# Graph network on one core: two and three early scatter tiles, the run-end mask moved into the norm, attributes turned four edges at a time

**Trace summary.** One profiled execution on the slowest core, in us unless ns is written; L12 is line 12 of the kernel. 1 busy time (PEld: TensorE's weight loads), 2 busy tenths in 40 slices (PEclk: granted clock), 3 DMA queues, 4 the chain that ended last, 5 costly groups with the idle time before them and its releaser, 6 DMA issues.

```text
span 3747.4 us, 58511 instructions
## 1 busy us (share of the span) xinstructions
PE 2796.6 (75%) x16380; PEld 1807.4 (48%) x16380; DVE 2670.3 (71%) x6911; ACT 2305.2 (62%) x4901; POOL 1905.5 (51%) x1583
## 2 busy tenths in 40 slices
PE   2004999877777777777898777888888877858887
PEld 2003666643433333433444355555555555547776
DVE  3003888677777777777899787788777777756776
ACT  2003999766656656666677665555555555539998
POOL 2772000166666656666400178888888888870000
PEclk9556999988888888988899898888788888879999
DMA  4213677423322323332222255555555555559998
GB/s 144 74 53 117 249 251 251 181 95 100 102 96 96 104 89 98 116 100 95 91 83 84 94 106 116 111 111 117 109 114 111 112 116 108 115 104 412 424 423 360
DMA packets 266476, 546.16 MB, mean 146 GB/s; under 512 B 82627, under 2 KB 159069, under 8 KB 228671
## 3 DMA queue, kind: packets, MB, share of 16 engines
q1 hardware_dynamic: 172287, 447.60, 34.5%
q0 software_dynamic: 94080, 97.34, 13.5%
HBM read 317.77 MB, written 235.91 MB: 148 GB/s over the span
## 4 chain that ended last, share of the span: by engine, by line
issue 21%; PE 20%; ACT 17%; DVE 12%; another core or an unknown queue 11%; POOL 11%; DMA 5%; SPq 2%; POOLq 0%; ACTq 0%; DVEq 0%
POOL sum_dram L588 6%; ACT d_n L990 6%; POOL x_dram L576 4%; PE bank L1177 3%; PE bank L1359 3%; ACT a_nd L1009 2%; PE bank L1256 2%; PE bank L1261 2%; DMA sum_dram<-b_sum,b_at 2%; PE bank L1211 2%; DVE f_ssp_out L941 2%; ACT turned L987 2%; ACT a_ns L1009 1%; PE bank L1328 1%
## 5 line engine op out<-in xcount | busy, mean ns | idle before, releaser
L588 POOL DMA_INDIRECT sum_dram<-b_sum,b_at x392 | 647.3, 1651 | 136.6 <-issue 106.8
L541 POOL DMA_INDIRECT a_xs<-in_x,index x392 | 392.8, 1002 | 600.0 <-ACT a_ns L1009 416.3
L546 POOL DMA_INDIRECT a_xd<-in_x,index x392 | 415.1, 1059 | 327.6 <-DVE a_base L810 182.8
L576 POOL DMA_INDIRECT x_dram<-b_xo,sidx x294 | 341.3, 1161 | 103.1 <-issue 90.9
L1211 PE MATMUL bank<-wl,turned 128*128 128x128 f32 x1568 | 238.0, 297 | 159.9 <-ACT turned L987 78.5
L1328 PE MATMUL bank<-b_rows,b_same 128*128 128x128 bf16 x4704 | 318.2, 230 | 23.2 <-issue 21.0
L712 DVE TENSOR_TENSOR d_x<-bank,d_x 128x512 f32<-128x512 f32 x196 | 134.0, 683 | 271.4 <-remote 212.1
L1328 PEld LDWEIGHTS bank<-b_rows,b_same 128*128 128x128 bf16 x4704 | 293.9, 104 | 31.5 <-issue 31.3
L1211 PEld LDWEIGHTS bank<-wl,turned 128*128 128x128 f32 x1568 | 199.4, 199 | 219.6 <-ACT turned L987 143.4
L987 ACT ACTIVATE turned<-bank 128x512 f32<-128x512 f32 x196 | 115.0, 587 | 282.1 <-remote 210.9
L990 ACT ACTIVATE d_n<-d_x,stat_d_shift,stat_d_rstd 128x128 f32<-128x128 f32 x686 | 283.9, 487 | 0.2 <-DVE stat_d_shift L624 0.2
(11 more groups left out here) (175 smaller groups left out, 7305.0 us busy)
## 6 DMA issues: line engine op xcount, KB each, us to landing
d_x<-in_x SPq DMA_DIRECT2D x49, 1024.0 KB, 6.8
x_dram<-d_x SPq DMA_DIRECT2D x49, 1024.0 KB
d_x<-x_dram SPq DMA_DIRECT2D x49, 1024.0 KB, 12.6
out<-d_x SPq DMA_DIRECT2D x49, 1024.0 KB, 8.8
sum_dram<-zero SPq DMA_DIRECT2D x48, 1024.0 KB
d_n<-sum_dram SPq DMA_DIRECT2D x25, 1024.0 KB, 10.5
x_end_dram<-a_x SPq DMA_DIRECT2D x98, 256.0 KB
b_x<-x_end_dram SPq DMA_DIRECT2D x98, 256.0 KB
```

The lines of the kernel that those rows point to most:

```text
L541: pool.indirect_dma_start(a_xs[i][:, j * F:(j + 1) * F], None, x, column(t, j)).then_inc(gathered[t % GSEM], 16)
L546: pool.indirect_dma_start(a_xd[i][:, j * F:(j + 1) * F], None, x, column(t, TILES + j)).then_inc(gathered[t % GSEM], 16)
L576: pool.indirect_dma_start(x1_dram, bass.IndirectOffsetOnAxis(ap=sidx[s][:, j:j + 1], axis=0), b_xo[s][:, j * F:(j + 1) * F], None, bounds_ ...
L588: pool.indirect_dma_start(sum_dram, bass.IndirectOffsetOnAxis(ap=b_at[s][:, j:j + 1], axis=0), b_sum[s][:, j * F:(j + 1) * F], None, compu ...
```

**Timings so far.**

- median of 3 runs: 3750.74 us (3749.33 to 3754.92)
- the profiled execution: 3749.37 us, span 3747.4 us
- TensorE matmul busy: 2796.6 us, 75%
- VectorE busy: 2670.3 us, 71%
- ScalarE busy: 2305.2 us, 62%
- GpSimd busy: 1905.5 us, 51%
- granted TensorE clock, mean: 0.86

**Reference program.**

```python
h = relu(layernorm(x));  x = x + attention(h, src, dst)
h = relu(layernorm(x));  x = x + message(h, edge_attr, edge_weight, src, dst)

# message(x, f_ij, rcut_ij, idx_i=src, idx_j=dst)
h = x @ W_in2f
Wij = (ssp(f_ij @ Wf1 + bf1) @ Wf2 + bf2) * rcut_ij[:, None]
agg = segment_sum(h[idx_j] * Wij, idx_i)
out = ssp(agg @ Wo1 + bo1) @ Wo2 + bo2       # ssp(x) = softplus(x) - log 2
```

**Modification.**

`EARLY` becomes a pair: chunks of even number scatter two tiles early, odd ones three, so two or one remain for the message stage. The gathers, formerly done at the front of each step for a chunk 24 ahead, are split into source and destination halves and spread over all 98 steps, each step beginning with its early scatters.

In the message stage the run-end flag (kept as `ends` in the setup and loaded by a small DMA, `b_end`) multiplies the normalisation's scale and shift, so rows that do not end a run become zero before the matmul. The multiply on the 512-wide result (`b_neg`) is gone and the scan reads the matmul's bank directly. `lower`, the triangle that is multiplied into `b_before`, is bf16 instead of f32. The attributes of four edges lie side by side in 32-column fields of one tile, padded once with the ones for the bias and zeros; one 128x128 transpose replaces four of 20 columns, one 128x128 copy replaces the strided 20x512 copy, and the first filter matmul is four matmuls with copies of `Wf1` that are zero outside one field. The attribute load reads rows of 20 numbers, four per partition, where it read 80 numbers in a piece. Some setup tiles share space with later stages.

```diff
-EARLY = 1
+EARLY = (2, 3)
@@ sync, message stage
+                sp.dma_start(b_end[s][:, :], ends[:, bass.ds(TILES * (NC - 1 - t), TILES)]).then_inc(b_end_ld[s], 16)
...
-                sp.dma_start(b_fa[s][:, :], attr_dram[bass.ds((NC - 1 - t) * C, C), :].rearrange("(p j) r -> p (j r)", p=P)).then_inc(b_fa_ld[s], 16)
+                sp.dma_start(b_fa[s][:, :].rearrange("p (j r) -> p j r", j=TILES)[:, :, 0:RBF],
+                             attr_dram[bass.ds((NC - 1 - t) * C, C), :].rearrange("(j p) r -> p j r", p=P)).then_inc(b_fa_ld[s], 16)
@@ gpsimd, attention stage (gathers is split into gather_src and gather_dst)
+            def spread(src, dst, scatter):
+                halves = [(f, t) for t in range(DEPTH, NC) for f in (src, dst)]
+                done = 0
+                for t in range(NC):
+                    scatter(t)
+                    until = min(len(halves), max(-(-len(halves) * (t + 1) // NC), 2 * (t + 6 - DEPTH)))
+                    for f, g in halves[done:until]:
+                        f(g)
+                    done = max(done, until)
...
-                for j in range(EARLY):
+                for j in range(EARLY[s]):
...
-            for t in range(NC + 2):
-                if t + DEPTH < NC:
-                    gathers(t + DEPTH)
-                if t >= 2:
-                    early_scatters(t - 2)
+            spread(gather_src, gather_dst, early_scatters)
@@ gpsimd, message stage
-                for j in range(EARLY, TILES):
+                for j in range(EARLY[1 - s], TILES):
@@ vector
-                dve.tensor_tensor(a_xo[s][:, 0:EARLY * F], a_x1[s][:, 0:EARLY * F], bo_row[:, 0:EARLY * F], ALU.add).then_inc(early_ready, 1)
+                dve.tensor_tensor(a_xo[s][:, 0:early(s)], a_x1[s][:, 0:early(s)], bo_row[:, 0:early(s)], ALU.add).then_inc(early_ready, 1)
...
-                dve.tensor_tensor(b_xo[s][:, EARLY * F:], b_x[s][:, EARLY * F:], bo_row[:, EARLY * F:], ALU.add).then_inc(b_xo_ready, 1)
+                dve.tensor_tensor(b_xo[s][:, early(1 - s):], b_x[s][:, early(1 - s):], bo_row[:, early(1 - s):], ALU.add).then_inc(b_xo_ready, 1)
+            def mask_b(k, u):
...
+                dve.tensor_tensor(st["sq"][:, 0:TILES], st["rstd"][:, 0:TILES], b_end[s][:, :], ALU.mult).then_inc(b_masked, 1)
+                dve.wait_ge(b_masked, t + 1)
+                dve.scalar_tensor_tensor(out=st["shift"][:, 0:TILES], in0=st["sum"][:, 0:TILES], scalar=-0.5, in1=st["sq"][:, 0:TILES],
+                                         op0=ALU.mult, op1=ALU.mult).then_inc(b_shift, 1)
...
-                    dve.scalar_tensor_tensor(out=b_neg[:, :], in0=b_goes[o][:, :], scalar=1.0, in1=bank[3][:, :],
-                                             op0=ALU.subtract, op1=ALU.mult).then_inc(b_neg_ready, 1)
+                    dve.tensor_tensor_scan(b_fill[o][:, ::-1], b_goes[o][:, ::-1], bank[3][:, ::-1],
+                                           0.0 if t0 == 1 else b_fill[s][:, 0:1], ALU.mult, ALU.add).then_inc(b_fill_ready, 1)
...
-                    dve.tensor_tensor_scan(b_fill[o][:, ::-1], b_goes[o][:, ::-1], b_neg[:, ::-1],
-                                           0.0 if t0 == 1 else b_fill[s][:, 0:1], ALU.mult, ALU.subtract).then_inc(b_fill_ready, 1)
...
-                    shifts(dve, stat_e[o], TILES, b_rstd, b_shift, t + 2)
+                    mask_b(k, u + 1)
@@ scalar
-                                          scale=st["rstd"][:, j:j + 1], bias=st["shift"][:, j:j + 1])
+                                          scale=st["sq"][:, j:j + 1], bias=st["shift"][:, j:j + 1])
...
-                    act.activation(b_f[0:RBF, :].rearrange("r (p j) -> r j p", j=TILES),
-                                   bank[0][0:RBF, :].rearrange("r (j p) -> r j p", j=TILES), ACT.Copy).then_inc(b_f_ready, 1)
+                    if t0 >= 1:
+                        act.wait_ge(b_z1, t)
+                    act.activation(b_f[:, :], bank[0][:, 0:P], ACT.Copy).then_inc(b_f_ready, 1)
@@ tensor
-                    turn_tiles(bank[0], b_fa[s], width=RBF).then_inc(b_fa_turned, 1)
+                    pe.transpose(bank[0][:, 0:P], b_fa[s][:, :], ident[:, :]).then_inc(b_fa_turned, 1)
...
-                    pe.matmul(bank[1][:, :], wf1[0:RBF + 1, :], b_f[0:RBF + 1, :], start=True, stop=True).then_inc(b_z1, 1)
+                    for j in range(TILES):
+                        last = pe.matmul(bank[1][:, j * P:(j + 1) * P], wf1[:, j * F:(j + 1) * F], b_f[:, :], start=True, stop=True)
+                    last.then_inc(b_z1, 1)
```

More of the change, by code:

```diff
@@ L101, in gnn @@
         wl = sb("wl", [P, F]); neg_wl = sb("neg_wl", [P, F]); wr = sb("wr", [P, F]); wlr = sb("wlr", [P, F])
-        win = sb("win", [P, F]); wf1 = sb("wf1", [32, F]); wf2 = sb("wf2", [P, F])
+        win = sb("win", [P, F]); wf1 = sb("wf1", [P, TILES * F]); wf2 = sb("wf2", [P, F])
         wo1 = sb("wo1", [P, F]); wo2 = sb("wo2", [P, F])
         ident = sb("ident", [P, P])
-        heads = sb("heads", [P, F])
         att_relu = sb("att_relu", [P, F])
@@ L109, in gnn @@
         cols = sb("cols", [P, 8])
-        bo1_all = sb("bo1_all", [P, P])
-        bo2_all = sb("bo2_all", [P, F])
         bo_row = sb("bo_row", [P, TILES * F])
[L113 to L116, removed]
         bias3 = sb("bias3", [3, 4, F], BF16)
@@ L121, in gnn @@
         columns = sb("columns", [P, 8 * NC])
+        ends = sb("ends", [P, TILES * NC])
         dump = sb("dump", [P, TILES])
         dump_i = sb("dump_i", [P, TILES], I32)
-        lower = sb("lower", [P, TILES * P])
+        lower = sb("lower", [P, TILES * P], BF16)
         clear_rows = N + C - (NG - 1) * GROUP
@@ L193, in gnn @@
             weight_f = at("weight_f", [P, C])
+            lower_f = at("lower_f", [P, TILES * P])
+            rows3 = at("rows3", [3, 3 * F])
+            part3 = at("part3", [3, 3, 2 * F])
+            part3b = at("part3b", [3, 2, 2 * F], BF16)
+            sel3 = at("sel3", [3, 2, 2 * F])
+            bo1_all = at("bo1_all", [P, P])
+            bo2_all = at("bo2_all", [P, F])
+            heads = at("heads", [P, F])
         with ExitStack() as place:
@@ L198, in gnn @@
             b_x = at2("b_x", [P, TILES * F])
-            b_fa = at2("b_fa", [P, TILES * RBF])
+            b_fa = at2("b_fa", [P, TILES * 32])
             b_goes = at2("b_goes", [P, C], BF16)
@@ L205, in gnn @@
             b_h = at("b_h", [P, C])
-            b_f = at("b_f", [32, C])
+            b_f = at("b_f", [P, P])
             b_abs = at("b_abs", [P, C])
@@ L210, in gnn @@
             b_s1 = at("b_s1", [P, C])
-            b_neg = at("b_neg", [P, C])
+            b_end = at2("b_end", [P, TILES])
             b_fill = at2("b_fill", [P, C])
@@ L265, in gnn @@
         x1_ready = sem("x1_ready"); early_ready = sem("early_ready")
-        b_x_ld = sems("b_x_ld"); b_fa_ld = sems("b_fa_ld"); b_goes_ld = sems("b_goes_ld"); b_w_ld = sems("b_w_ld")
+        b_x_ld = sems("b_x_ld"); b_end_ld = sems("b_end_ld"); b_fa_ld = sems("b_fa_ld"); b_goes_ld = sems("b_goes_ld"); b_w_ld = sems("b_w_ld")
         b_src_ld = sems("b_src_ld"); sidx_ld = sems("sidx_ld"); b_col_ld = sems("b_col_ld")
         x1_scattered = sems("x1_scattered"); added = sems("added")
-        ones_set = sem("ones_set"); b_six = sem("b_six"); b_sumdif = sem("b_sumdif"); b_sq = sem("b_sq")
+        ones_set = sem("ones_set"); wf1_ld = sem("wf1_ld"); b_six = sem("b_six"); b_sumdif = sem("b_sumdif"); b_sq = sem("b_sq")
         b_var = sem("b_var"); b_logv = sem("b_logv"); b_rstd = sem("b_rstd"); b_shift = sem("b_shift")
@@ L275, in gnn @@
         b_s1_ready = sem("b_s1_ready"); b_turned = sem("b_turned"); b_h_ready = sem("b_h_ready")
-        b_hf = sem("b_hf"); b_filter = sem("b_filter"); b_neg_ready = sem("b_neg_ready")
+        b_hf = sem("b_hf"); b_filter = sem("b_filter"); b_masked = sem("b_masked")
         b_fill_ready = sem("b_fill_ready"); b_t_ready = sem("b_t_ready"); b_msg_ready = sem("b_msg_ready")
@@ L284, in gnn @@
         f_exp = sem("f_exp"); f_ln = sem("f_ln"); f_s = sem("f_s"); f_y = sem("f_y"); f_out = sem("f_out")
-        N_CONST = 17
+        N_CONST = 15
         N_RAW = 9
@@ L291, in gnn, with early, late @@
         ROUNDS = (NG - 1 - RX) // RX
-        LATE = 16 * (TILES - EARLY)
+        def early(s):
+            return EARLY[s] * F
+        def late(s):
+            return 16 * (TILES - EARLY[1 - s])
         def node_rows(a, g):
@@ L310, in _ @@
                 const(tile[:, :], a)
-            const(wf1[0:RBF, :], Wf1)
-            const(wf1[RBF:RBF + 1, :], bf1.rearrange("(a f) -> a f", a=1))
             const(cols[:, 0:1], att.rearrange("h (c o) -> (h c) o", o=1))
@@ L345, in _ @@
             sp.wait_ge(pool_setup, 2)
+            for j in range(TILES):
+                sp.dma_start(wf1[32 * j:32 * j + RBF, j * F:(j + 1) * F], Wf1).then_inc(wf1_ld, 16)
+                sp.dma_start(wf1[32 * j + RBF:32 * j + RBF + 1, j * F:(j + 1) * F], bf1.rearrange("(a f) -> a f", a=1)).then_inc(wf1_ld, 16)
```

(71 more changed lines are left out.)

**Outcome.** Run time went up by 1.4%.

The kernel became 1.35 per cent slower: 3796.48 us median (3780.09 to 3813.63, 9 runs) against 3744.56 us (3731.39 to 3754.92, 10 runs), ratio 1.0135 with a 95% interval of 1.0112 to 1.0159. The profiled execution spans 3801.4 us against 3747.4 us, 54.0 us more, from the first instruction to the last.

The account below looks back on a forecast made before the run. The prediction took GpSimd's issue to bound the message stage, then, with fewer scatters, the wait for the previous chunk's adds to land. Sum: 3751 - 125 (message) + 45 (attention) + 5 (setup) = 3676 us, range 3595 to 3760.

Parts of the forecast that it names:

- the charge for the attention stage: Attention stage: the added 147 scatters were charged 45 us.
- Spreading moves the cost of the gathers rather than removing it: Attention stage: 13 chunks in 200 us with gathers, 16 without; spreading them over all chunks was credited with no saving.
- The message stage: Message stage: 11.3 us a chunk, 1.3 us less over 96 chunks, about 125 us saved.
- the full 2.3 us of moved scatters: Message stage: 1.5 scatters a chunk leave GpSimd, so issue alone would allow 10.4 us; not expected in full.
- the 6.5 us that was feared: Message stage: landing of a chunk's adds, 4.84 us before, might grow to 6.5 us under small attribute packets.
- The other engines are not what ends the chunk, so I credit nothing: Message stage: VectorE loses a 0.68 us multiply, ScalarE and TensorE part of the attribute turn; no saving counted.
- The 5 us charged for the setup: Setup: the change was expected to add about 5 us.
- The strongest other side: Longer landing keeps message stage at 12.6 us, attention pays 50 to 60 us: 3805 us; slower overall given 0.14.

**Why the prediction was wrong.**

- **The outcome.** 3676 us was forecast, faster; measured were 3796.48 us, ratio 1.0135 (1.0112 to 1.0159). The main cause: the 147 indirect DMAs that GpSimd issues in addition in the attention stage lengthen that stage by 215.6 us (1553.7 us with two and three early tiles, 1338.1 us with one, all else as in the change). They save 77.9 us in the message stage (1139.3 to 1061.4 us). With one early tile the rest of the change makes the kernel faster, 3666.79 us, ratio 0.9798 (0.9757 to 0.9839).

- **The step that failed** is the charge for the attention stage: 45 us for the moved scatters, 0.31 us each, for which the prediction gave no row. They cost 215.6 us, 1.47 us each, nearly five times as much. That is close to the 1.52 us by which the prediction priced a scatter in the message stage, but GpSimd's time is not what is paid: GpSimd stood idle for 923.0 us before its scatters in the changed kernel, and fills (zeros written to an unused tile) that spend about as much of its time without a DMA cost nothing (the stage went from 1338.1 down to 1211.3 us). The price shows at the engines that wait for TensorE's results: their waits for matmuls that had ended before by the profile rose, from the kernel before to the changed one, for ScalarE's read `a_hs` alone from 59.4 to 151.4 us. Scatters with all indices out of bounds, which write nothing, lengthened the stage by 160.2 us; as many tiles stored from the DMA queue, each in one piece, cost nothing (kernel ratio 0.9801, against 0.9798 without).

- **Breaks between the issues take the price away.** Three fills a chunk on GpSimd, about 1.6 us together, put between the scatters and the gathers of the changed kernel with all its DMAs kept, cut the attention stage from 1553.7 to 1325.8 us and the kernel to 3579.5 us, ratio 0.9589 (0.9565 to 0.9612). This was shown. Not shown are the path on which the issues hold back TensorE's results and whether the length of a sequence sets the price: mean lengths do not put the runs in order, and the message stage of the kernel before has longer sequences with smaller waits of this kind.

- **"Spreading moves the cost of the gathers rather than removing it"**: with one early tile, spreading took 38.1 us off the attention stage (1376.2 to 1338.1 us; kernel ratio 0.9922 (0.988 to 0.9963) to 0.9798 (0.9757 to 0.9839)). With two and three early tiles no effect is shown: 1536.1 us without spreading and 1553.7 us with it, at kernel ratios of 1.0147 and 1.0135 with intervals that overlap. The rows on which the step rested, 13 chunks in 200 us with gathers and 16 without, were read as a cost of the gathers as such. They show the same late results, already there in the kernel before: ScalarE's waits of this kind add up to 41.2 us in the 200 us with gathers, and there is none in the 200 us without. With fills and one early tile the whole stage ran at 12.5 us a chunk, 16 in 200 us, gathers and all.

- **The message stage** was forecast at 11.3 us a chunk instead of 12.6, 125 us saved, all of it by the moved scatters; it took 10.94 us instead of 12.16 and saved 118.0 us. The mechanism was right: the full 2.3 us of moved scatters did not come, because GpSimd then waits for the landing of the adds of the chunk before, 129.6 us in 50 chunks where it had been 8.4 us in 6. The sum was near by luck. The pace before, 12.16 us from scan to scan, had been put 0.4 us too high, and the moved scatters saved 77.9 us only; the rest came from edits that were credited with nothing. The landing did not grow to the 6.5 us that was feared: nine landings in the chain of work between 3265 and 3400 us lasted 3.21 to 5.33 us, against 4.84 us in the one that was read before.

- **"The other engines are not what ends the chunk, so I credit nothing"**: the message-stage edits alone (mask in the norm, bf16 triangle, four-edge turn) shortened that stage by 33.4 us and brought a kernel ratio of 0.9922 (0.988 to 0.9963). By the sum of its issue times the gain came through GpSimd, whose scatters took 1068 ns instead of 1166 and whose adds 1628 instead of 1653; that this is the whole of it was not shown. The 5 us charged for the setup did not show either: the first scan of the attention stage starts 2.3 us earlier than before.

- **The strongest other side** that was named, a longer landing under the many small packets, did not come about. Its time, 3805 us, was near the measured one for another reason, by luck.

**What to carry to other kernels.**

An engine that shows idle time is not free to take more work if its instructions disturb others: before moving indirect DMAs from one stage to another, compare how fast the receiving stage runs with them and without, and ask which engine's wait grows. Here the rate of chunks, 13 in 200 us with gathers and 16 without, was the warning, as were the waits that the profile calls "remote", for matmuls that had ended before. Where such waits stand beside sequences of indirect DMAs, try a break in the sequence: the same work with fills in between ran 5.4% faster (0.9589 against 1.0135).

**What the runs showed that was not expected.**

Time wasted on GpSimd made the kernel faster: with about 1.6 us of fills for each of 147 places, the attention stage took 1211.3 us instead of 1338.1 us, at one early tile. TensorE's results reached the engines that wait for them up to 10 us late by the profile in the attention stage, and not for want of GpSimd's time. The Trainium skill ("SBUF — State Buffer", section "Who interferes with whom") says that TensorE and ScalarE never wait on another engine for an SBUF port and that a DMA never contends with a compute engine; no run here shows a port as the cause, but the runs show that indirect DMAs issued in addition can hold up TensorE's results all the same. In the message stage GpSimd's scatters and adds follow each other in longer sequences still, and such waits are smaller (in the kernel before, 5.5 us in VectorE's list and 34.4 us in ScalarE's, of 1179.4 us), so gathers, or the straight-line code of the attention stage, may be part of the condition; that was not tried.
